# Quantised hidden state in one tile and two halves, and four PSUM banks for the swapped keys

## The edit

The four tiles of 1024 columns for the rounded hidden state become one of 4096, at the same place in memory. VectorE rounds it in two halves, after one wait for all eight transposes of the subtile before, in place of four quarters with a wait each. The swapped keys go through banks 0, 1, 2, 3, 2, 3, 2, 3 in place of 2 and 3 in turn, with the waits that this needs on both sides.

```diff
-        hq4 = [at(f"hq_tm{i}", [128, 1024], BF16, 174 * KB + 2 * KB * i)
-               for i in range(4)]
+        hq_tm = at("hq_tm", [128, FI], BF16, 174 * KB)
...
+                KSB = [0, 1, 2, 3, 2, 3, 2, 3]
                 t.wait_ge(SM["c_qkvev"], 24 * (i + 1))
                 for pc in range(8):
-                    if i * 8 + pc >= 2:
+                    if pc == 0 and i >= 1:
+                        t.wait_ge(SM["c_Atev"], 16 * i - 2)
+                    elif pc == 1 and i >= 1:
+                        t.wait_ge(SM["c_AVev"], 16 * i - 2)
+                    elif pc >= 4:
                         t.wait_ge(SM["v_ksw"], i * 8 + pc - 1)
-                    t.matmul(P[2 + pc % 2][:], c_sw[:], kt[:, pc * 512:(pc + 1) * 512],
+                    t.matmul(P[KSB[pc]][:], c_sw[:], kt[:, pc * 512:(pc + 1) * 512],
                              start=True, stop=True).then_inc(SM["t_ksw"], 1)
...
             def hqT(k, b):
-                t.wait_ge(SM["v_hq"], 4 * k + b // 2 + 1)
+                t.wait_ge(SM["v_hq"], 2 * k + (1 if b < 4 else 2))
...
-                hsl = hq4[(4 * k + b // 2) % 4]
                 for kk in range(4):
-                    j = (b % 2) * 4 + kk
+                    j = b * 4 + kk
                     ins = t.matmul(P[6 + b % 2][:, kk * 128:(kk + 1) * 128],
-                                   hsl[:, j * 128:(j + 1) * 128], c_id[:],
+                                   hq_tm[:, j * 128:(j + 1) * 128], c_id[:],
                                    start=True, stop=True)
...
-                    v.tensor_copy(ktx[:, pc * 512:(pc + 1) * 512], P[2 + pc % 2][:]).then_inc(SM["v_ksw"], 1)
+                    v.tensor_copy(ktx[:, pc * 512:(pc + 1) * 512],
+                                  P[[0, 1, 2, 3, 2, 3, 2, 3][pc]][:]).then_inc(SM["v_ksw"], 1)
...
-                for qq in range(4):
-                    if k >= 1:
-                        v.wait_ge(SM["t_hqT"], 8 * (k - 1) + 2 * (qq + 1))
-                    hs = slice(qq * 1024, (qq + 1) * 1024)
+                if k >= 1:
+                    v.wait_ge(SM["t_hqT"], 8 * k)
+                for hh in range(2):
+                    hs = slice(hh * 2048, (hh + 1) * 2048)
                     TS(m_sb[:, hs], m_sb[:, hs], ln2[:, L + 43:L + 44], MAGIC, ALU.mult, ALU.add)
                     v.drain()
-                    TS(hq4[qq][:], m_sb[:, hs], MAGIC, None, ALU.subtract).then_inc(SM["v_hq"], 1)
+                    TS(hq_tm[:, hs], m_sb[:, hs], MAGIC, None, ALU.subtract).then_inc(SM["v_hq"], 1)
                     v.drain()
```

More of the change, by code:

```diff
@@ L347, in t_at @@
                     BA = P[6] if (bb % 2 == 0 or bb == NBAT - 1) else P[0]
+                    if bb == 1:
+                        t.wait_ge(SM["v_ksw"], i * 8 + 1)
                     t.wait_ge(SM["v_A"], ib + 1)
@@ L361, in t_av @@
                     BV = P[7] if (bb % 2 == 0 or bb == NBAT - 1) else P[1]
+                    if bb == 1:
+                        t.wait_ge(SM["v_ksw"], i * 8 + 2)
                     t.wait_ge(SM["c_Atev"], ib + 1)
```

## What the kernel has to compute

```python
x = x + _L0_attn_ref(_layernorm(x), Wqkv, Wproj, bproj)   # 16 heads of 64, softmax over the heads of one token
x = x + _L0_ffn_ref(_layernorm(x), w_gate, w_up, w_down)

def _act_quant(x):
    scale = 127.0 / jnp.clip(jnp.max(jnp.abs(x), axis=-1, keepdims=True), 1e-05)
    return jnp.clip(jnp.round(x * scale), -128.0, 127.0) / scale

def _bitlinear(x, w):
    return jnp.einsum('bsi,oi->bso', _act_quant(x), _weight_quant(w))   # w becomes -1, 0 or 1, times a scale

gate = jax.nn.silu(_bitlinear(x, w_gate))    # 1024 -> 4096
up = _bitlinear(x, w_up)                     # 1024 -> 4096
return _bitlinear(gate * up, w_down)         # 4096 -> 1024
```

## Where the time went without the edit

| | |
|---|---|
| runs of the kernel | 6169.22 and 6455.77 us |
| profiled execution, time | 6174.37 us |
| profiled execution, span of the slowest core | 6172.8 us (8 cores: 6104.8 to 6172.8) |
| busy, of the span | TensorE 74%, VectorE 45%, ScalarE 36% |
| chain that ended last, by engine | TensorE 56%, VectorE 17%, ScalarE 10% |
| chain, rounding ahead of the transposes | L889 3%, L891 3% |
| TensorE idle before the transposes of `hq_tm` (L482) | 310.1 us, 302.8 of it for ScalarE's copy to `hq_fm` |
| mean granted TensorE clock, from 2750 to 5350 us (gate and up) | 0.92 |

### Profiler output for the unedited kernel

The page is one execution under the profiler, slowest core; times in us unless marked ns, Lnnn a source line. Parts: engine busy times, 40 slices in busy tenths (PEclk is TensorE's granted clock), DMA queues, the critical chain, the costliest instruction groups (busy, mean ns, idle before and its releaser), DMA issues.

```text
span 6172.8 us, 87058 instructions; the slowest of 8 cores (6104.8 to 6172.8 us)
## 1 busy us (share of the span) xinstructions
PE 4588.8 (74%) x28932; PEld 2183.7 (35%) x28932; DVE 2788.9 (45%) x5536; ACT 2208.4 (36%) x5274; POOL 115.8 (2%) x175
## 2 busy tenths in 40 slices
PE   0006777777777777657888878888888887899999
PEld 0003333333333333323333333333333333344444
DVE  0364334443334444256666666666666665011111
ACT  3204444544444544324444444444444444000000
POOL 0010000000000000000000000000000000000000
PEclk9998887777787777779999999999999998899999
DMA  9891100000100000131110111111111111544444
GB/s 261 284 305 49 56 28 29 28 29 28 56 28 28 28 29 29 51 117 38 42 42 36 41 42 38 42 42 39 38 42 42 38 42 37 182 150 151 155 155 132
DMA packets 89828, 467.18 MB, mean 76 GB/s; under 512 B 7347, under 2 KB 7476, under 8 KB 64820
## 3 DMA queue, kind: packets, MB, share of 16 engines
q1 hardware_dynamic: 55924, 293.82, 14.8%
q0 software_dynamic: 33472, 167.79, 7.3%
HBM read 310.58 MB, written 159.38 MB: 76 GB/s over the span
## 4 chain that ended last, share of the span: by engine, by line
PE 56%; DVE 17%; ACT 10%; issue 7%; DMA 6%; DVEq 3%; another core or an unknown queue 1%; SPq 0%; ACTq 0%; POOL 0%; POOLq 0%
PE pb L526 14%; PE pb L333 11%; PE pb L496 11%; PE pb L504 10%; PE pb L389 5%; ACT esb L596 3%; DVE m_sb L889 3%; DVE hq_tm L891 3%; DMA stage<-wgT 2%; PE pb L482 1%; ACT L650 1%; ACT u_sb L653 1%; DVE ln L813 1%; DVE ln L812 1%
## 5 line engine op out<-in xcount | busy, mean ns | idle before, releaser
L496 PE MATMUL pb<-wgq_sb,xq_fm 128*128 128x512 bf16 x4096 | 1079.6, 411 | 80.3 <-ACT xq_fm L637 80.3
L504 PE MATMUL pb<-wuq_sb,xq_fm 128*128 128x512 bf16 x4096 | 1012.3, 392 | 0.0
L526 PE MATMUL pb<-wdq_sb,hq_in 128*128 128x512 bf16 x4096 | 886.4, 380 | 38.5 <-DMA hq_in<-hq_scr 38.5
L333 PE MATMUL pb<-xn_fm,wqkvT_sb 128*128 128x512 bf16 x3072 | 703.8, 394 | 28.2 <-ACT xn_fm L553 28.2
L866 DVE SCALAR_TENSOR_TENSOR m_sb<-u_sb,agm,silug 128x512 f32<-128x512 f32 x512 | 382.9, 748 | 572.4 <-ACT u_sb L653 571.7
L504 PEld LDWEIGHTS pb<-wuq_sb,xq_fm 128*128 128x128 bf16 x4096 | 415.6, 101 | 536.5 <-issue 93.6
L526 PEld LDWEIGHTS pb<-wdq_sb,hq_in 128*128 128x128 bf16 x4096 | 401.2, 98 | 523.4 <-issue 41.7
L496 PEld LDWEIGHTS pb<-wgq_sb,xq_fm 128*128 128x128 bf16 x4096 | 403.5, 104 | 516.6 <-issue 198.5
L650 ACT ACTIVATE silug<-pb,agm 128x512 f32<-128x512 f32 x512 | 355.4, 694 | 358.9 <-PE pb L496 237.4
L914 DVE SCALAR_TENSOR_TENSOR out_sb<-pb,gam,xnsub 128x512 f32<-128x512 f32 x128 | 96.1, 751 | 830.9 <-PE pb L526 830.9
L333 PEld LDWEIGHTS pb<-xn_fm,wqkvT_sb 128*128 128x128 bf16 x3072 | 308.5, 101 | 418.4 <-issue 81.0
(11 more groups left out here) (123 smaller groups left out, 5049.6 us busy)
## 6 DMA issues: line engine op xcount, KB each, us to landing
xnsub<-xnew_scr SPq DMA_DIRECT2D x128, 512.0 KB, 3.5
hq_scr<-hq_fm POOLq DMA_DIRECT2D x64, 1024.0 KB, 4.2
hq_in<-hq_scr SPq DMA_DIRECT2D x64, 1024.0 KB, 7.5
stage<-wgT SPq DMA_DIRECT2D x16, 2048.0 KB, 14.7
stage<-wuT SPq DMA_DIRECT2D x16, 2048.0 KB, 11.1
stage<-wdT SPq DMA_DIRECT2D x16, 2048.0 KB, 10.9
x_sb<-x SPq DMA_DIRECT2D x16, 2048.0 KB, 10.9
xnew_scr<-xnew POOLq DMA_DIRECT2D x16, 2048.0 KB, 13.1
```

The lines of the kernel that those rows point to most:

```text
L333: ins = t.matmul(P[2 + c % 2][:], wqkvT[:, m * 3072 + c * 128: m * 3072 + (c + 1) * 128], xn_fm[:, m * 512:(m + 1) * 512], start=(m == 0), ...
L496: ins = t.matmul(P[[2, 3, 0][jg % 3]][:], xq_fm[k % 2][:, m * 128:(m + 1) * 128], wgq[:, m * FI + pc * 512: m * FI + (pc + 1) * 512], star ...
L504: ins = t.matmul(P[[4, 5, 1][jg % 3]][:], xq_fm[k % 2][:, m * 128:(m + 1) * 128], wuq[:, m * FI + pc * 512: m * FI + (pc + 1) * 512], star ...
L526: ins = t.matmul(P[j % 4][:], hq_in[k % 2][:, m * 128:(m + 1) * 128], wdq[:, m * 1024 + pc * 512: m * 1024 + (pc + 1) * 512], start=(m == ...
```

## Measured

Change in run time: -3.0%.

The change made the kernel faster: the ratio to the kernel before is 0.970, with a 95% interval of 0.963 to 0.978.

The account below looks back on a forecast made before the run. The chain of waits through VectorE in the gate and up stage was taken to set the period. From 6174 us, 80 for the chain, 105 for the clock and 5 for the banks gave 5984; predicted 5985 us, range 5925 to 6095.

Parts of the forecast that it names:

- The chain's own share: Gate and up stage: fewer, larger quantising operations take about 1.25 us from the chain that sets the period, 64 times, 80 us.
- The clock's share: Gate and up stage: TensorE's clock fall is avoided in two subtiles of three, worth another 105 us.
- this step: Gate and up stage: TensorE's idle time shrinks to about 4.0 us, less than the 4.4 us after which its clock fell.
- price of a fall: Gate and up matmuls after a clock fall take 3.41 and 2.63 us, normally 1.73 each: 2.6 us lost per subtile.
- The four banks: Swapped keys on four banks remove part of the 61 us VectorE sits idle before those copies, taken as 5 us.
- The waits: Gate and up stage: first half ready about 0.3 us after TensorE asks, within its idle time; eight-transpose wait already met.

## Afterwards

### Why the prediction was right, and where it was not

The main cause: the gate and up stage is paced by a chain that ends in TensorE's release (VectorE rounds subtile k, then takes the statistics of k+3, then ScalarE's square root, then its evacuations). Rounding in two halves made this chain 1.3 us shorter in each subtile, 82 us in all, and cut what TensorE's lower clock costs behind its wait by another 78 us; the stage lost 160 us. With two VectorE operations added behind the rounding, which put the 1.3 us back and change no wait or signal, the stage went from about 2385 to about 2540 us and the kernel from 6000 to 6146 us; the kernel before had 2544 us and 6170 us. The halves alone, without the four banks, took 6014 us.

**The chain's own share was right.** The prediction took 1.25 us a subtile and 80 us in all from the cost of VectorE operations by size. From the first rounding to the statistics, 6.87 us became 5.56, and subtiles without clock loss behind the stall took 36.57 us, against 37.87 us in the kernel before with its stall filled by repeated products. That is 1.30 us, 82 us over 63 subtiles.

**The clock's share was too large, and for a wrong reason.** The prediction said that a stall of 4.0 us would end before the clock falls, since in one row the fall came 4.4 us into a stall, so that two falls in three would be avoided, worth 105 us. The stall of 4.0 us came out as forecast (3.94 us), but this step failed. The granted clock over such a stall was 0.96, which by an estimate from its two levels puts the fall 3.6 us into it, and on the slowest core the products were slow behind all 34 stalls of 3.86 us or more. The trace of the kernel before already had falls behind stalls of 3.57 us, in subtiles that the prediction did not read.

The falls behind the stall dropped from 61 to 34 of 61 subtiles in another way. In the other 27 the clock was at its lower level at the start of the subtile, around the break in which the input is transposed (idle 1.09 and 1.19 us). There it slows the first of the eight pieces, which only shortens the stall that follows (2.0 to 2.6 us in place of 3.94), and such a stall left the clock up each time. The loss moved to a place where it is free. In the kernel before 14 subtiles also began at the lower level, but with the longer chain their stall was still about 3.6 us, and the clock fell behind it. Why the start is at the lower level in 27 subtiles and not in 14 is open.

In numbers, the four transposes and the gate and up products behind the stall took 2.18 us a subtile more than at the upper clock in the kernel before, and 0.90 us after: 1.28 us, 78 us over 61 subtiles, where 105 us were forecast. The prediction's price of a fall was too high as well: it took the 2.6 us of one subtile for the gate and up products, and their mean was 2.05 us. Chain and clock together are the 160 us that the stage lost.

That the clock's loss was real in the kernel before, and no mere mark of waiting, was shown by filling its stall with 3.46 us of repeated products: 976 matmuls more, and some 130 us less (6040 us). The level behind the stall can be read from the products: eight took 3.41 us or 1.73 us, 426 or 216 ns each. (The Trainium skill, "TensorE: Matmul & The Clock Gate", section "Wait — 56ns, not 53.3ns?", gives 426.7 ns between starts of 512 columns at 1.2 GHz and 215.7 ns at 2.4 GHz; the trace agrees.) What is left of the loss in the changed kernel could not be had by the same means. With 1.73 us of filler the kernel took 5989 to 5992 us and the clock still fell behind 32 of 61 stalls; with 3.46 us it took 6008 us or more, with the loss at the start of the subtiles and TensorE itself as the pace-setter.

**The four banks were undersized.** The prediction gave them 5 us. With the banks alone the kernel took 6161 us against 6169 us or more, and taking them out of the changed kernel cost 9 us or more (6014 to 6032 against 6000 to 6005 us). The four copies without gaps explain about 5 us at most (VectorE's eight copies of one tile went from 5.87 to 5.53 us, over 16 tiles). On most cores the attention stage was 20 us shorter, and with that came a higher mean clock (0.78 against 0.77): TensorE's matmuls took 32 us less in that stage, and its idle time did not fall (515 and 520 us on the two cores compared). The prediction gave the clock no part in this stage; why four banks raise it is open.

**The waits cost next to nothing.** The prediction had the first half ready 0.3 us after TensorE asks for it, within the idle time. From 2700 to 5000 us TensorE waited seven times for a rounded half, 2.2 us in all. VectorE's wait for all eight transposes of the subtile before was never behind idle time in the changed kernel, as forecast.

With 82 us for the chain, 78 us for the clock and about 10 us for the banks the sum is 170 us, against 164 to 174 us measured and 190 us forecast. That the forecast of 5985 us came close is in part luck: the clock's term rested on the step that failed, and was off by only 27 us.

### What to carry to other kernels

When an engine stands idle at the end of a chain through another one, shorten the chain, and count fixed costs per operation there: two VectorE operations of 2048 columns in place of four of 1024 saved 0.65 us each time. Then look at what the wait does to TensorE's clock: here the 1.3 us taken from the chain brought as much again through the clock (82 and 78 us), and a clock loss ahead of the stall was free while one behind it was not. Useless work in a stall shows in one run how much the clock costs; it is a measurement, and not a thing to keep when the loss only moves.

### What the runs showed of the hardware that was not expected

The changed kernel without filler, with 1.73 us and with 3.46 us of it had mean stalls of 3.2, 1.6 and 0.0 us and lost clock in different places: behind the stall in 34 of 61 subtiles, again behind it in 32 of 61, and at the start of 61 of 62. Yet all three had the same stage, 2380 to 2387 us, and the same mean period, 37.5 to 37.6 us a subtile. So the mean period seems to settle at one value while the place of the loss gives way. What sets that value was not tested.

The length of an idle time did not decide alone whether the clock fell: 2.12 us was followed by the lower level and 2.39 us by the upper one in the same kernel, and the same break of 1.09 and 1.19 us at the start of a subtile was followed by the lower level in 15 of 62 subtiles before and in 61 of 62 with the full filler.

In the attention stage, cores that run the same program took 2063 or 2105 to 2113 us before, and mostly 2080 to 2095, but up to 2114 us, with four banks. The mean granted clock of the stage goes with it: 0.79 at 2063 us, 0.78 at 2080 to 2095 us, 0.77 at 2104 us and above. Since the time is that of the slowest core, a gain of 20 us on most cores is worth less in it.
